# The rank-32 correction of layer 0 as one single-pass product over stacked high and low rows

**Trace summary.** One profiled execution on the slowest core, in us unless ns is written; L12 is line 12 of the kernel. 1 busy time (PEld: TensorE's weight loads), 2 busy tenths in 40 slices (PEclk: granted clock), 3 DMA queues, 4 the chain that ended last, 5 costly groups with the idle time before them and its releaser, 6 DMA issues.

```text
span 92.2 us, 1709 instructions
## 1 busy us (share of the span) xinstructions
PE 86.2 (94%) x588; PEld 82.1 (89%) x588; DVE 55.5 (60%) x195; ACT 32.7 (35%) x93; POOL 23.1 (25%) x47
## 2 busy tenths in 40 slices
PE   5997999999999999989999999999999999998950
PEld 5966999998999999968999999999999899997830
DVE  0044998226558904087599288669558689552980
ACT  5266859646135423231151321223140423222010
POOL 7993003999530043122000201200200200000000
PEclk9999999999999999999999999999999999999999
DMA  2999999833410399300008320030003030000035
GB/s 44 363 325 355 391 403 359 262 114 98 138 49 0 110 287 199 71 4 4 0 0 208 140 82 32 0 114 0 0 0 121 0 114 0 4 0 0 0 132 209
DMA packets 7018, 10.90 MB, mean 118 GB/s; under 512 B 738, under 2 KB 4322, under 8 KB 7010
## 3 DMA queue, kind: packets, MB, share of 16 engines
q1 hardware_dynamic: 7010, 10.80, 36.3%
HBM read 7.70 MB, written 2.10 MB: 106 GB/s over the span
## 4 chain that ended last, share of the span: by engine, by line
PE 76%; DVE 10%; DMA 6%; issue 1%; ACT 1%; SPq 1%; DVEq 0%
PE acc L362 45%; PE layer L443 10%; DMA cat_w_n<-in_cat_w_dram 6%; PE layer L362 4%; PE bank_x_u L362 3%; PE layer L395 3%; PE layer L354 2%; PE bank_x_u L354 2%; PE layer L453 2%; PE acc L507 1%; DVE gated L854 1%; PE bank_x_u L403 1%; PE bank_gated L354 1%; PE bank_gated L395 1%; PE acc L513 1%
## 5 line engine op out<-in xcount | busy, mean ns | idle before, releaser
L362 PE MATMUL acc<-m_b,x_t 128*128 128x408 f32 x84 | 17.9, 356 | 0.0
L362 PEld LDWEIGHTS acc<-m_b,x_t 128*128 128x128 f32 x84 | 15.1, 188 | 0.0
L362 PE MATMUL acc<-cat_w_s 128*128 128x256 f32 (+1 forms) x84 | 13.8, 315 | 0.5 <-DVE cat_w_s L775 0.5
L362 PEld LDWEIGHTS acc<-cat_w_s 128*128 128x128 f32 x84 | 12.4, 188 | 1.3 <-DVE cat_w_s L775 1.3
L362 PE MATMUL acc<-m_a,x_t 128*128 128x256 f32 x84 | 12.3, 285 | 0.0
L362 PEld LDWEIGHTS acc<-m_a,x_t 128*128 128x128 f32 x84 | 11.2, 191 | 0.1
L309 POOL CAST m_b<-lora_g 128x64 fp32r<-128x64 f32 x8 | 2.6, 329 | 30.9 <-PE acc L362 30.9
L443 PE MATMUL layer<-m,x_t 128*128 128x168 f32 x64 | 10.3, 306 | 0.0
L775 DVE TENSOR_TENSOR cat_w_s<-cat_w_n,cat_w_s 128x512 fp32r<-128x512 f32 (+3 forms) x8 | 5.8, 760 | 6.6 <-ACT cat_w_s L643 6.6
L443 PEld LDWEIGHTS layer<-m,x_t 128*128 128x128 f32 x64 | 9.4, 189 | 0.0
L643 ACT ACTIVATE x_t<-x_f 128x512 fp32r<-128x512 f32 x8 | 5.1, 632 | 8.4 <-DVE x_f L823 8.2
(11 more groups left out here) (104 smaller groups left out, 147.2 us busy)
## 6 DMA issues: line engine op xcount, KB each, us to landing
x_t<-in_x_turned_dram SPq DMA_DIRECT2D x4, 512.0 KB, 4.5
cat_w_n<-in_cat_w_dram SPq DMA_DIRECT2D x4, 452.0 KB, 4.7
out_dram<-y SPq DMA_DIRECT2D x7, 256.0 KB, 2.0
w_cat_n<-in_w_cat_dram SPq DMA_DIRECT2D x4, 340.5 KB, 7.4
g_stack<-g SPq DMA_DIRECT2D x3, 196.0 KB, 4.7
cat_w_n<-in_cat_w_dram SPq DMA_DIRECT2D x1, 512.0 KB, 8.5
lora_a_g<-in_lora_a_dram SPq DMA_DIRECT2D x8, 64.0 KB, 2.0
exp_b_n<-in_exp_b_dram SPq DMA_DIRECT2D x1, 512.0 KB, 7.7
```

The source lines that it names most:

```text
L362: last = pe.matmul(dst, left[a], right[b], start=start and n == 0, stop=stop and n == 2, skip_group_check=True)
```

**Old kernel.**

- median of 3 runs: 94.32 us (94.08 to 94.83)
- profiled execution: time / span: 94.15 us / 92.2 us
- TensorE busy, matmul / weight load: 86.2 us (94%) / 82.1 us (89%)
- VectorE busy: 55.5 us (60%)
- ScalarE busy: 32.7 us (35%)
- GpSimd busy: 23.1 us (25%)
- chain that ended last: TensorE 76%, VectorE 10%, DMA 6%, ScalarE 1%
- granted TensorE clock: full in all 40 slices

**Reference program.**

```python
# layer 0, per batch entry b (8 of them), x[b] is 128 x 512
base   = x @ weight.T + bias
ax     = x @ lora_A[label[b]]                  # rank 32
h_in   = base + 0.5 * (ax @ lora_B.T)
logits = h_in @ route_w.T                      # 8 experts
h      = h_in @ A.T                            # 8 experts x rank 16 = 128
x1     = x + (one_hot(top1) * top1_logit * h) @ Bw.T
```

**Modification.** The correction's moving and stationary operands become fp32r. `u0` now holds, turned to rows, the high part of `0.5 * ax` twice, then its low part, then two columns of ones; `g0` holds against them the high part of the composed matrix, its low part, its high part again, and the bias row as a high and a low part. The 128 inner rows of one pass thus carry the three products and the bias. `adapt0` writes 256 columns, of which 136 are used. The low part of u is made by VectorE (`low_u0`), so `turn_u0` waits for VectorE instead of ScalarE. The composition (`multiply_bias0`) gets a stationary of 128 columns, laid out by GpSimd, so that its result has the rows of `g0`; it stands before the product of layer 1's third block instead of after the first `score0` pair, and VectorE makes the low rows of `g0` (`low_g0`).

```diff
-        g0 = sb("g0", [P, SIDE])
+        g0 = sb("g0", [P, 2 * P], F32R)
+        w0_bias = sb("w0_bias", [P, KC, P])
...
+            pool.tensor_copy(w0_bias[:, :, 0:U_ONE].rearrange("p c (n r) -> p c n r", r=R0),
+                             w0_cat0_n[:, :, at:at + R0].unsqueeze(2).to_broadcast([P, KC, U_ONE // R0, R0])
+                             ).then_inc(w0_bias_placed, 1)
...
             def multiply_bias0():
+                pe.wait_ge(w0_bias_placed, 2)
                 for j in range(KC):
-                    last = pe.matmul(bank[0:U0, 0:SIDE], w0_cat0_n[:, j, D + SIDE:D + SIDE + U0],
+                    last = pe.matmul(bank[:, 0:SIDE], w0_bias[:, j, :],
                                      w0_cat0_n[:, j, D:D + SIDE], start=j == 0, stop=j == KC - 1, skip_group_check=True)
...
             def turn_u0(q, side):
-                pe.wait_ge(u0_copied, 2 * q + side + 1)
+                pe.wait_ge(u0_low, 2 * q + side + 1)
...
-                pe.matmul(bank_l0[side][:, 0:SIDE], u0_t[:, side, :], g0[:, :], start=False, stop=True,
+                pe.matmul(bank_l0[side][:, 0:2 * P], u0_t[:, side, :], g0[:, :], start=False, stop=True,
...
             for k in range(KC):
                 multiply_w0(k)
+            multiply_bias0()
             pe.wait_ge(cat1_w1_low, W1_LOW_ALL)
             multiply_w1(2, 0)
             pe.wait_ge(m0_copied, 1)
             score0(0, 0)
             score0(0, 1)
-            multiply_bias0()
...
+            filled(F_G0)
+            act.wait_ge(zeroed, Z_U1)
+            copy(g0[:, 0:SIDE], banks[BANK_OF[F_G0]][:, 0:SIDE]).then_inc(prep_high, 1)
             act.wait_ge(exp_b_in, 16)
             copy(exp_b0_s[HIGH]...
             high_m1(2, 0)
-            copy_u0(0, 0)
+            high_u0(0, 0)
             act.wait_ge(lora1_gathered, 16 * B)
             copy(lora_b1_s[HIGH]...
-            copy_u0(0, 1)
-            filled(F_G0)
-            act.wait_ge(zeroed, Z_U1)
-            copy(g0[0:U0, :], banks[BANK_OF[F_G0]][0:U0, 0:SIDE]).then_inc(prep_high, 1)
+            high_u0(0, 1)
...
+            def low_u0(q, side):
+                dve.wait_ge(u0_high, 2 * q + side + 1)
+                dve.scalar_tensor_tensor(out=u0[:, side, U_LOW:U_ONE], in0=bank_l0[side][:, SIDE:N0], scalar=SCALE0,
+                                         in1=u0[:, side, 0:R0].bitcast(F32), op0=ALU.mult, op1=ALU.subtract
+                                         ).then_inc(u0_low, 1)
...
             dve.tensor_copy(m0[1][:, :, 0:SIDE], m0[0][:, :, 0:SIDE]).then_inc(m0_copied, 1)
+            low_g0()
             sum_m1(2, 0)
+            low_u0(0, 0)
+            low_u0(0, 1)
...
             for p in range(PAIRS - 1):
                 q = p + 1
+                low_u0(q, 0)
                 low_u1(p, 0)
                 if p > 0:
                     low_gated1(p - 1, 1)
+                low_u0(q, 1)
+                if p > 0:
                     sum_y(p - 1, 1)
```

More of the change, by code:

```diff
@@ L97, in adaln_ffn_kernel @@
         x1_t = [[sb(f"x1_t{i}_{h}", [P, KC, 2, P], F32R) for h in range(2)] for i in range(2)]
-        u0 = sb("u0", [P, 2, P])
-        u0_t = sb("u0_t", [P, 2, P])
+        u0 = sb("u0", [P, 2, P], F32R)
+        u0_t = sb("u0_t", [P, 2, P], F32R)
         top0 = sb("top0", [P, 2, 8])
@@ L166, in adaln_ffn_kernel @@
         prep_filled, prep_high, prep_low, m1_low = (sem(n) for n in ("prep_filled", "prep_high", "prep_low", "m1_low"))
-        l0_scored, u0_copied, u0t_filled, u0t_copied, l0_ready = (
-            sem(n) for n in ("l0_scored", "u0_copied", "u0t_filled", "u0t_copied", "l0_ready"))
+        w0_bias_placed, u0_high, u0_low, g0_ready = (sem(n) for n in ("w0_bias_placed", "u0_high", "u0_low", "g0_ready"))
+        g0_low = sem("g0_low")
+        l0_scored, u0t_filled, u0t_copied, l0_ready = (
+            sem(n) for n in ("l0_scored", "u0t_filled", "u0t_copied", "l0_ready"))
         gated0_ready, gated0t_filled, gated0t_high, gated0t_low, x1_filled, x1_summed, x1_high, x1_low = (
@@ L176, in adaln_ffn_kernel @@
                              "y_filled", "y_ready", "dve_step"))
-        F_M1 = ((2, 0), (3, 1), (6, 8), (11, 12))
-        F_M0, F_M0_LAST, F_G0 = 4, 5, 7
+        F_M1 = ((2, 0), (3, 1), (7, 8), (11, 12))
+        F_M0, F_M0_LAST, F_G0 = 4, 5, 6
         F_G1 = 9
-        BANK_OF = (5, 7, 4, 6, 1, 3, 4, 0, 5, 4, 5, 6, 7)
+        BANK_OF = (5, 7, 4, 6, 1, 3, 0, 4, 5, 4, 5, 6, 7)
         NOT_ON_DVE = (F_M0, F_M0_LAST, F_G0)
@@ L191, in adaln_ffn_kernel @@
         WARM = 8
-        Z_G0, Z_U0, Z_U1, Z_G1_STACK = 1, 2, 3, 4
+        Z_G0, Z_U0, Z_BIAS, Z_U1, Z_G1_STACK = 1, 2, 3, 4, 5
+        U_HIGH, U_LOW, U_ONE = 0, 2 * R0, 3 * R0
+        G_LOW, G_BIAS = R0, 3 * R0
         def high_of(n):
@@ L287, in _ @@
                       allow_small_or_imprecise_dtypes=True).then_inc(const_step, 1)
-            pool.memset(g0[:, :], 0.0).then_inc(zeroed, 1)
-            pool.memset(u0[:, :, :], 0.0).then_inc(zeroed, 1)
+            pool.memset(g0[:, :].bitcast(F32), 0.0).then_inc(zeroed, 1)
+            pool.memset(u0[:, :, :].bitcast(F32), 0.0).then_inc(zeroed, 1)
+            pool.memset(w0_bias[:, :, :], 0.0).then_inc(zeroed, 1)
             pool.wait_ge(zeroed, Z_U0)
-            pool.memset(u0[:, :, R0:U0], 1.0).then_inc(const_step, 1)
+            pool.memset(u0[:, :, U_ONE:U_ONE + 2].bitcast(F32), 1.0).then_inc(const_step, 1)
             pool.memset(u1[:, :, :, :].bitcast(F32), 0.0).then_inc(zeroed, 1)
@@ L322, in low_m1 @@
                 low(m1[LOW], m1_f[:, c % 2, a:b], m1[HIGH]).then_inc(m1_low, 1)
+            for k in range(KC):
+                pool.wait_ge(w0_cat0_in[k], 16)
+            pool.wait_ge(zeroed, Z_BIAS)
+            at = D + SIDE
+            pool.tensor_copy(w0_bias[:, :, 0:U_ONE].rearrange("p c (n r) -> p c n r", r=R0),
+                             w0_cat0_n[:, :, at:at + R0].unsqueeze(2).to_broadcast([P, KC, U_ONE // R0, R0])
+                             ).then_inc(w0_bias_placed, 1)
+            pool.tensor_copy(w0_bias[:, :, U_ONE:U_ONE + 2],
+                             w0_cat0_n[:, :, at + R0:at + U0].to_broadcast([P, KC, 2])).then_inc(w0_bias_placed, 1)
             low_m1(0, 1)
@@ L447, in turn_u0 @@
             def turn_u0(q, side):
-                pe.wait_ge(u0_copied, 2 * q + side + 1)
-                turn(bank_l0[side][:, U0_T:U0_T + P], u0[:, side, :], start=False).then_inc(u0t_filled, 1)
+                pe.wait_ge(u0_low, 2 * q + side + 1)
+                turn(bank_l0[side][:, U0_T:U0_T + P], u0[:, side, :].bitcast(F32), start=False).then_inc(u0t_filled, 1)
             def adapt0(q, side):
                 pe.wait_ge(u0t_copied, 2 * q + side + 1)
-                pe.matmul(bank_l0[side][:, 0:SIDE], u0_t[:, side, :], g0[:, :], start=False, stop=True,
+                pe.matmul(bank_l0[side][:, 0:2 * P], u0_t[:, side, :], g0[:, :], start=False, stop=True,
                           skip_group_check=True).then_inc(l0_ready, 1)
@@ L552, in _ @@
             multiply_w1(2, 1)
-            pe.wait_ge(*high_of(F_G0))
+            pe.wait_ge(g0_ready, 1)
             adapt0(0, 0)
@@ L652, in high_m1, with high_u0 @@
                      ).then_inc(prep_high, 1)
-            def copy_u0(q, side):
+            def high_u0(q, side):
                 act.wait_ge(l0_scored, 2 * q + side + 1)
-                copy(u0[:, side, 0:R0], bank_l0[side][:, SIDE:N0], scale=SCALE0).then_inc(u0_copied, 1)
+                copy(u0[:, side, 0:U_LOW].rearrange("p (n r) -> p n r", r=R0),
+                     bank_l0[side][:, SIDE:N0].unsqueeze(1).to_broadcast([P, U_LOW // R0, R0]), scale=SCALE0
+                     ).then_inc(u0_high, 1)
             def copy_u0t(q, side):
@@ L739, in _ @@
                 q = p + 1
-                copy_u0(q, 0)
+                high_u0(q, 0)
                 high_u1(p, 0)
@@ L743, in _ @@
                     high_gated1(p - 1, 1)
-                copy_u0(q, 1)
+                high_u0(q, 1)
                 copy_u1t(p, 0)
@@ L814, in route0, with low_g0 @@
                                   ).then_inc(gated0_ready, 1)
+            def low_u0(q, side):
[3 more added lines that the diff above has]
+                                         ).then_inc(u0_low, 1)
+            def low_g0():
+                bank = banks[BANK_OF[F_G0]]
+                dve.wait_ge(*high_of(F_G0))
+                low(g0[G_LOW:G_LOW + R0, 0:SIDE], bank[G_LOW:G_LOW + R0, 0:SIDE], g0[G_LOW:G_LOW + R0, 0:SIDE]
+                    ).then_inc(g0_low, 1)
+                low(g0[G_BIAS:P, 0:SIDE], bank[G_BIAS:P, 0:SIDE], g0[G_BIAS:P, 0:SIDE]).then_inc(g0_low, 1)
+                dve.wait_ge(g0_low, 2)
+                dve.tensor_copy(g0[G_BIAS:G_BIAS + 1, 0:SIDE], bank[G_BIAS:G_BIAS + 1, 0:SIDE]).then_inc(g0_ready, 1)
             def low_gated0(q, side):
```

**Estimate beforehand.** TensorE was taken to bound the kernel around the change, broken by VectorE only at the routing. A prologue about 0.5 us longer (0.7 us late, less 0.22, routing delayed) and nothing from the loop gave 94.85 us, range 94.2 to 95.6.

**Effect.** The edit cost 0.53% of the run time.

| | before | after |
|---|---|---|
| median of 20 runs | 94.50 us (94.08 to 95.46) | 95.06 us (94.30 to 96.11) |
| ratio, with 95% interval | | 1.0053 (1.0031 to 1.0074) |
| span of the profiled execution | 92.2 us | 93.7 us |
| VectorE busy | 55.5 us | 57.1 us |
| VectorE's share of the chain that ended last | 10% | 20% |

The kernel became slower by 0.5%, about 0.5 us (0.29 to 0.70 us by the interval).

What follows compares the result with a forecast made beforehand.

Steps and rivals of the forecast that it cites:

- The loop gives nothing: Three loop pairs: corrections shortened by 0.22 us a pair only lengthen TensorE's wait for VectorE, giving about nothing.
- ScalarE's 1.10 us copy as what makes the transpose late: Prologue: this copy, between the two copies of u and about 1.05 us later, ends near 22.6 and delays the second u.
- The transpose was to come 0.7 us late: Prologue: new low part of u ends near 22.85, so the second transpose starts about 0.7 us after TensorE is free.
- The composition was to cost the same: Prologue: the composition's 1.05 us moves ahead at the same cost, no longer covering the time from second score product to transpose.
- The first pair was to keep its 0.22 us: Prologue: only this pair of corrections, 0.46 us cut to 0.24, keeps its saving of 0.22 us.
- the routing's start: Prologue: the routing's start is delayed too, counted without its own size into the prologue's loss of about 0.5 us.
- 0.5 was forecast: Prologue in total: transpose about 0.7 us late, less 0.22 us, with the routing delayed too, about 0.5 us longer.
- The way to the slower side: Loop: low part of u makes transposes wait some 0.2 us in each of three passes; chance of over 1% slower 0.22.

**Why the prediction was right, and where a step of it failed.**

The prediction was 94.85 us, about 0.5 us more than before, with nothing gained in the loop. Measured were 95.06 us beside 94.50, a ratio of 1.0053 (1.0031 to 1.0074).

**The main cause.** The composition (four products in two passes each, about 1 us of TensorE) had stood between the second score product and the transpose of the second u. It needs neither, so it covered the time in which ScalarE copies u. Moved ahead it leaves TensorE with nothing to do there: in the kernel after, the second transpose waits 0.43 us and its weight load 0.70 us. With half of another product (0.71 us) put into that gap, and all else of the change kept, the kernel took 94.33 us beside 94.34 us of the kernel before, ratio 0.9997 (0.9964 to 1.0029). With the composition moved ahead and nothing else changed, the ratio was 1.0068 (1.0041 to 1.0095): the move alone brings the loss. The prologue, from the first product of the composed layer-0 matrix to the first score product of the second pair, took 21.85 us before and 22.22 us after. By the profiles, the account of these 0.37 us is, to rounding:

- composition: 1.05 to 0.93 us, -0.12;
- from the end of the scores to the end of the transposes: 0.37 us before (22.51 - 21.09 - 1.05), of which about 0.15 us is a gap behind the composition; 23.62 - 22.75 = 0.87 us after; +0.50;
- corrections: 0.46 to 0.24 us, -0.22;
- transposes of the gated rows: 0.23 us before, 27.55 + 0.33 - 27.43 = 0.45 us after, +0.22.

A further part of the loss may lie at the end of the program, where SyncE waits 0.5 us for TensorE's queue instead of 0.2 us; how much of that reaches the timed execution stays open.

The Trainium skill, "Perfetto Trace Analysis", section "Optimization Strategy", advises to look for the gaps on the engine that bounds a stretch and to find which semaphore ends each. The trace agrees: the gap ahead of the second transpose, 0.70 us at its weight load and ended by VectorE's write of u, is where the time is lost, and filling it took the loss away.

**The loop gives nothing: right.** The prediction said that a pair's corrections would save 0.22 us and that TensorE would only wait longer for VectorE. The profile after shows both: the pair takes 0.24 us where it took 0.46, and in the third pass the weight load of the next transpose of layer 1 waits 0.39 us where it waited 0.15. The loop, from there to layer 1's first correction of the last pair, took 46.45 us before and 46.48 after. When most of VectorE's layer-0 routing was left out of the loop in both kernels, the loops took 45.64 and 45.17 us, and the ratios to the kernel before without that cut fell to 0.9943 for the kernel before and 0.9906 for the changed one: the saving is there, and VectorE's chain hides it. The Trainium skill, in "Perfetto Trace Analysis", section "Identifying the Most-Contended Engine", judges TensorE by the busy share of its weight loads, beside the share of its peak that it reaches, and would optimize the most contended engine first. That share is 89% before, against VectorE's 60%, and yet the shorter work there brought nothing in this loop; here the measured waits decide.

**The step that failed: ScalarE's 1.10 us copy as what makes the transpose late.** The prediction moved that copy 1.05 us later, let it delay the second u, and so came to a transpose 0.7 us late. In the kernel after, the copy of u starts at 22.79 us, 0.04 us behind the end of the scores. The chain of that profile does run over the 1.10 us copy, which ends at about the same moment as the scores. With the 1.10 us copy put behind that of u, and all else of the change kept, ScalarE waited 0.92 us for the scores, the transpose's weight load still waited 0.70 us, and the ratio to the kernel before was 1.0070 (1.0042 to 1.0099). What sets the wait is the hop: 0.55 us from the end of the scores to the start of the second transpose, of which the new low part on VectorE is about 0.25 us (with the composition moved and no low part, the weight load waited 0.45 us).

**Terms that were mis-sized.** The transpose was to come 0.7 us late, and the transposes ended 0.50 us later than before. The composition was to cost the same and became 0.12 us cheaper. The first pair was to keep its 0.22 us; it loses them again at the second gated transpose, which waits for VectorE's routing (the weight load waits 0.32 us there). Shorter corrections did not start that routing sooner: it begins 0.48 us behind the product that stands ahead of the corrections in both kernels (24.41 - 23.93 before, 25.53 - 25.05 after), as VectorE first takes up that product's result. The prediction only hinted at that with the routing's start. That the total came out so near is in part luck, as the errors cancel in part: the prologue became 0.37 us longer in the profiles where 0.5 was forecast, inside the interval of the timed difference (0.29 to 0.70 us).

**The way to the slower side.** The low part was to make the loop's transposes wait as well, for 95.5 us. The loop's stretch, 46.48 beside 46.45 us, shows no such cost.

How the timed loss splits between the move (ratio 1.0068 by itself) and the single pass (1.0053 with the move) stays open within the intervals of the two.

**What to carry to other kernels.**

Before a piece of work is moved ahead on an in-order engine, ask what it was covering where it stood: here about 1 us of products hid a hop over other engines, and half a product put in its place took the loss away. A product made cheaper pays only where nothing else ends the next wait; see which engine's chain runs beside it, and shorten that first. And two things that end within about 0.1 us of each other, as ScalarE's copy and the score products did here, can't be told apart from one trace; taking one of them away from that place settled it, by the rows of the wait and not by the time alone.

**What the hardware showed that was not expected.**

- The composition's four fp32 products of 136 columns, two passes each, took 0.93 us in the chain with a stationary of 128 columns and 1.05 us with one of 33, wherever it stood. With 33 columns the next weight load also stood idle for 0.21 us, which the one behind the stationary of 128 columns did not. The composition moved ahead with 33 columns, with ScalarE's copies swapped, by the chain:

```profile
16.48 1.05 PE bank_x_u L403 x8
```

The weight load behind it, by the timeline:

```profile
17.45 2.07 PEld L362 LDWEIGHTS acc<-cat_w_s 128*128 128x128 f32 x12 [0.21 <-issue]
```

The weight load behind the composition of the kernel after:

```profile
18.07 2.08 PEld L380 LDWEIGHTS acc<-cat_w_s 128*128 128x128 f32 x12
```

- A transpose of 128 x 128 that follows on other work takes 0.11 us in the chain, and one that TensorE had to wait for takes 0.33 us. Matmul ends are modelled in the profile, so how much of the 0.22 us between them is a true cost stays open.
